# First stage of an eight-core transformer kernel: four batches weighed on GpSimd, the core's own rows turned behind the shifts, the quotient on VectorE in whole rows

## The chip, the cores and the metric

The kernel runs on all 8 cores of one Trainium2 chip, every core with the same program on other rows. The time is the device time of the slowest core, in microseconds (us). A core has TensorE (matrix products and transposes, written PE in the profile), VectorE (DVE), ScalarE (ACT), GpSimd (POOL) and SyncE (SP), which issues most transfers. Each engine works through its own queue in order and waits on semaphores.

## What is computed

Four blocks of gated cross-attention and feed-forward work on x of 16 x 128 x 256. The change touches the first cross-attention (a WKV recurrence over 128 time steps, with the normalized x as keys and the context as values), the rounding of the first feed-forward (fp8 steps) next to it, and one instruction of the second cross-attention (retention).

```python
def _wkv(time_decay, time_first, k, v):        # scanned over the time steps
    w, u = -exp(time_decay), time_first
    ww = u + kt
    q = maximum(pp, ww)
    e1, e2 = exp(pp - q), exp(ww - q)
    y_t = (e1 * aa + e2 * vt) / (e1 * bb + e2)
    # aa, bb, pp: decayed sums of exp(k) v and of exp(k), and their maximum

x = x + tanh(g_xattn[0]) * _L0_xattn_ref(.., layernorm(x), ctx)     # _wkv
x = x + tanh(g_ffn[0])   * _L0_ffn_ref(layernorm(x), ..)            # both operands rounded to fp8, one product
x = x + tanh(g_xattn[1]) * _L1_xattn_ref(layernorm(x), ctx, ctx, ..)  # retention, a norm of its output, a gate
```

## The kernel before

A core owns 16 of the 128 time steps of all 16 batches: 256 rows, held as NT = 2 tiles of 128 rows by 256 channels (`g.x`). For the recurrence it needs the sums over all earlier time steps, and it computes them itself from the whole x (`xs`, 16 batches of 128 time steps by 256 channels, loaded in LOADS = 4 groups of BL = 4 batches).

`first_phase` (from line 212) does it so. VectorE takes statistics of each batch (`statistics`, `moments`, group by group). GpSimd computes the reciprocal root and the shift of each group (`scales_and_shifts(n)`, whose line 121 is the root and line 448 the shift; n = 4 is the group of the core's own rows). ScalarE writes `e` = exp of the normalized x, one instruction a batch (line 375), and then the own rows, normalized (`xn`, line 385). Each `e` is multiplied by `lag`, the decay by age: BY_POOL = 6 batches by GpSimd (`weigh` in its block, line 440), ten by VectorE in two instructions (`weigh(lo, hi)`, line 516). VectorE then multiplies by the context into `xs` (`times_v(n)`, line 521). `wait_weighed(eng, n)` makes an engine wait until group n is weighed, by whichever engine has it.

TensorE sums over time with a matrix of ones: `state_b(n)` adds group n of `e` to part 0 (the denominator's state), `state_a(n)` group n of `xs` to part 1 (the numerator's); eight matmul records each, line 626. `own_rows()` (line 620) transposes the own rows to channels by rows, and `k_made` lets ScalarE compute `e1` and `e2` (lines 395, 396). `transposed(part)` (line 643) turns a finished part, after ScalarE has copied it (lines 400, 409). TensorE takes all of this in one order written by hand, with `keep_busy(.., count)` between, 2 x count small products on ones whose result nobody reads (line 163, "fillers" in this text).

Then VectorE scans `sb` and `sa` (line 554), GpSimd adds `den` (line 470), ScalarE takes 1/den as exp(-ln den) into `rough` (lines 417, 420, one instruction a half of the channels, h = 0, 1), and the quotient is num x rough x (2 - den x rough): VectorE computes den x rough by halves (line 575), GpSimd num x rough by halves (`scaled`, line 474, semaphore `y_parts`), VectorE the rest (line 579). The steps of `e4m3_steps` (lines 138 to 141) round the fp8 weights `w_in`: the first two lie ahead of the quotient, the third (line 140) runs on VectorE while GpSimd computes the root of the fp8 norm (`beside` of `fp8_norm.on_vector`), the fourth later.

`retention_phase` is the next stage. GpSimd computes eight `experts_low` tiles (`lows`, line 874) in it, six early and two after `y_ready`. VectorE's `keys_done(b)` (line 796) is one instruction on 1024 columns per tile b, for a later stage; `keys_done(1)` stands ahead of the statistics of the retention's output (`bn_stats`, line 821). TensorE runs 60 fillers behind the products of line 941. ScalarE's `sum_sizes` (line 170) reads the `bit_raw` weights, which SP loads at line 362. Every stage is a block, and the engines meet at its end.

## Time and profile before

| | |
|---|---|
| median of 3 runs | 265.89 us (264.63 to 282.42) |
| the profiled execution | 266.82 us |
| its span on the slowest core, 7 | 264.8 us |
| spans of cores 0 to 6 | 264.7, 262.4, 261.8, 261.5, 261.2, 263.5, 261.1 us |
| busy on core 7 | TensorE 220.7 us (83%), VectorE 169.3 (64%), ScalarE 133.8 (51%), GpSimd 112.5 (42%) |
| read from memory | 27.90 MB |

The span reaches from the first to the last instruction of a core; the time of a run is some 2 us longer. A busy TensorE includes its fillers. The timeline lists instructions in order of time, and those of one kind that follow each other are merged into one line with their count.

### The profile page before, as it was taken

Reading aid. Unit: us, or ns where it says so; the run is one execution under the profiler, and the core shown is the slowest. Engines: PE = TensorE matmul, PEld = TensorE weight load, DVE = VectorE, ACT = ScalarE, POOL = GpSimd, SP = SyncE. Lnnn points to the kernel's source line nnn. Section 1 sums busy time; section 2 is a strip of 40 time slices with the busy share of each in tenths; the row PEclk is TensorE's granted clock in tenths of the full one; section 3 lists DMA queues with packets and bytes.
Section 4 is the critical chain, followed back from the end, with each engine's and each line's share of the span. In section 5 each row is a group of like instructions: output and inputs, shape, how many; then the busy total and the mean of one; then the engine's idle time right before and its main releaser. Section 6 shows DMA issues by size and latency. Waiting matters only on the chain. (4 is left out here: it accounts for less than half of the span.)

```text
span 264.8 us, 6634 instructions; the slowest of 8 cores (261.1 to 264.8 us)
## 1 busy us (share of the span) xinstructions
PE 220.7 (83%) x2663; PEld 191.0 (72%) x2663; DVE 169.3 (64%) x397; ACT 133.8 (51%) x279; POOL 112.5 (42%) x119
## 2 busy tenths in 40 slices
PE   0027999799989989999998988877799789997964
PEld 0025589787979979999988865545599768877742
DVE  0698578666635577555547868879525555666992
ACT  1393770387344476466424066678645246733711
POOL 1389141198510099788701099400100187004730
PEclk9999999999999999999999999999999999999985
DMA  5999999966330025730003800000000130000001
GB/s 101 300 352 338 314 326 339 340 196 214 119 123 0 2 65 179 225 128 2 0 2 86 318 0 4 2 0 2 0 2 0 44 138 4 2 2 2 2 0 40
DMA packets 9293, 28.57 MB, mean 108 GB/s; under 512 B 1390, under 2 KB 2542, under 8 KB 8240
## 3 DMA queue, kind: packets, MB, share of 16 engines
q1 hardware_dynamic: 9024, 27.33, 32.2%
q0 software_dynamic: 240, 0.83, 1.1%
q8 instruction: 21, 0.34, 0.5%
q14 instruction: 8, 0.07, 0.1%
HBM read 27.90 MB, written 0.26 MB: 106 GB/s over the span
## 5 line engine op out<-in xcount | busy, mean ns | idle before, releaser
L1234 POOL TENSOR_TENSOR experts_low<-ahead_moe_raw,experts_high 128x768 fp32r<-128x768 f32 x18 | 34.9, 1950 | 21.3 <-ACT experts_high L1202 21.3
L163 PE MATMUL wkv_ps_free<-all_ones_bf 128*128 128x128 bf16 x312 | 21.9, 234 | 13.6 <-POOL wkv_shift L448 13.6
L163 PEld LDWEIGHTS wkv_ps_free<-all_ones_bf 128*128 128x128 bf16 x312 | 20.1, 106 | 16.9 <-issue 16.8
L1506 DVE TENSOR_REDUCE ca_neg_max<-ca_ps_m 128x2 fp32r<-128x512 f32 x32 | 20.5, 685 | 3.4 <-PE ca_ps_m L1626 3.4
L1580 ACT ACTIVATE ca_prob<-ca_ps_s 128x512 f32<-128x512 f32 x32 | 16.5, 602 | 9.0 <-PE ca_ps_s L1647 8.3
L1275 DVE TENSOR_TENSOR moe_hid_l<-moe_hid,moe_hid_h 128x512 fp32r<-128x512 f32 x13 | 13.8, 1064 | 8.9 <-ACT moe_hid_h L1225 8.9
L1241 DVE TENSOR_TENSOR moe_silu<-moe_silu,moe_ps_u 128x512 f32<-128x512 f32 x13 | 8.9, 688 | 11.1 <-ACT moe_silu L1208 11.1
L874 POOL TENSOR_TENSOR experts_low<-ahead_moe_raw,experts_high 128x768 fp32r<-128x768 f32 x8 | 15.3, 1939 | 1.2 <-DVE ret_yn L832 1.0
L1335 PE MATMUL moe_ps_y<-experts_high,moe_hid_h 128*128 128x256 f32 x52 | 14.8, 285 | 0.6 <-DVE moe_hid_l L1275 0.6
L1314 PE MATMUL moe_ps_g<-experts_xh,experts_high 128*128 128x256 f32 x52 | 14.2, 294 | 1.3 <-POOL experts_low L1234 1.3
L1202 ACT CAST experts_high<-ahead_moe_raw 128x768 fp32r<-128x768 f32 x18 | 14.9, 830 | 0.4 <-PE moe_ps_y L1335 0.4
L1225 ACT CAST moe_hid_h<-moe_hid 128x512 fp32r<-128x512 f32 x13 | 8.1, 620 | 13.6 <-DVE moe_hid L1262 13.6
L1335 PE MATMUL moe_ps_y<-experts_low,moe_hid_h 128*128 128x256 f32 x52 | 14.7, 283 | 0.0
L1335 PE MATMUL moe_ps_y<-experts_high,moe_hid_l 128*128 128x256 f32 x52 | 14.7, 283 | 0.0
L1894 ACT ACTIVATE causal_prob<-causal_ps_s,causal_neg 128x128 f32<-128x128 f32 x32 | 11.3, 369 | 6.5 <-DVE causal_neg L1826 6.4
L1314 PE MATMUL moe_ps_g<-experts_xh,experts_low 128*128 128x256 f32 x52 | 13.6, 283 | 0.0
L1314 PE MATMUL moe_ps_u<-experts_xh,experts_high 128*128 128x256 f32 x52 | 13.6, 283 | 0.0
L1314 PE MATMUL moe_ps_u<-experts_xh,experts_low 128*128 128x256 f32 x52 | 13.6, 283 | 0.0
L1208 ACT ACTIVATE moe_silu<-moe_ps_g 128x512 f32<-128x512 f32 x13 | 7.8, 597 | 10.3 <-PE moe_ps_u L1314 10.3
L1647 PE MATMUL ca_ps_s<-ca_qs_max,all_kst 32*128 32x256 f32 x64 | 7.9, 324 | 5.4 <-ACT ca_prob L1580 5.4
L1314 PEld LDWEIGHTS moe_ps_g<-experts_xh,experts_high 128*128 128x128 f32 x52 | 9.9, 191 | 1.9 <-issue 1.0
L1801 POOL TENSOR_TENSOR causal_qbd<-causal_qt,all_causal_hmask 128x128 f32<-128x128 f32 x28 | 10.4, 409 | 2.1 <-ACT causal_qt L1878 2.1
(372 smaller groups left out, 674.7 us busy)
## 6 DMA issues: line engine op xcount, KB each, us to landing
ahead_moe_raw<-in_moe_w SPq DMA_DIRECT2D x13, 768.0 KB, 4.7
swi_w_swi_raw<-in_swi_w SPq DMA_DIRECT2D x1, 2304.0 KB, 9.8
wkv_xs<-in_x_all SPq DMA_DIRECT2D x4, 512.0 KB, 9.3
all_v<-in_ctx SPq DMA_DIRECT2D x2, 1024.0 KB, 13.9
all_vt<-in_ctx_t SPq DMA_DIRECT2D x1, 2048.0 KB, 24.9
all_bit_wq<-in_ca_k SPq DMA_DIRECT2D x1, 1024.0 KB, 17.8
ahead_ret_pack<-in_ret_pack SPq DMA_DIRECT2D x1, 1024.0 KB, 19.6
all_bit_raw<-in_bit_gate_w SPq DMA_DIRECT2D x1, 1024.0 KB, 23.6
```

Of the source, the lines that this page charges most:

```text
L163: nc.tensor.matmul(bank[:, 0:P], g.ones_bf[:], g.ones_bf[:], start=True, stop=True)
L874: nc.gpsimd.tensor_tensor(g.low[:, t % RING], g.moe_raw[:, t % RAW], g.high[:, t % RING], ALU.subtract).then_inc(w_low, 1)
L1202: nc.scalar.copy(g.high[:, t % ring], g.moe_raw[:, t % RAW]).then_inc(high_ready, 1)
L1234: nc.gpsimd.tensor_tensor(g.low[:, t % ring], g.moe_raw[:, t % RAW], g.high[:, t % ring], ALU.subtract).then_inc(low_ready, 1)
L1241: nc.vector.tensor_tensor(silu[:, p % 2], silu[:, p % 2], ps_u[p % 2][:], ALU.mult).then_inc(prod_ready, 1)
L1275: nc.vector.tensor_tensor(hid_l[:, p % 2], hid[:, p % 2], hid_h[:, p % 2], ALU.subtract).then_inc(hid_l_ready, 1)
L1314: ins = nc.tensor.matmul(dst[:, cols], wt[:, t % ring, at], xt[:, h], start=(m == 0), stop=(m == 3 * CH - 1))
L1335: ins = nc.tensor.matmul(ps_y[:, r], ht[:, p % 2, at], wt[:, t % ring, 2 * C:3 * C], start=(t == 0 and m == 0 and r == 0), stop=(t == tile ...
L1506: nc.vector.tensor_reduce(neg_max[:, u % 2, :, m, MAXROW:MAXROW + 1], ps_m[(NBLK * u + m) % 3][:], AX.X, ALU.max, negate=True).then_inc(ma ...
L1580: nc.scalar.activation(prob[:, u % 3, m], ps_s[e % 3][:], ACT.Exp).then_inc(s_taken, 1)
L1801: ins = eng.tensor_tensor(qbd[:, b, h], qt[:, h, b].rearrange("p (o t) -> p o t", o=1).to_broadcast([P, HH, TO]), hmask[:].rearrange("p (i ...
L1894: nc.scalar.activation(prob[:, n % 2, i], ps_s[n % 2][:, i], ACT.Exp, bias=neg[:, u:u + 1], accum_out=total[:, u:u + 1]).then_inc(prob_rea ...
```

## The change

On GpSimd, BY_POOL goes from 6 to 4, batches 0, 1 and 2 are weighed in one go after the shifts of group 1, and batch 3 after those of group 2. VectorE weighs batches 4 to 11 in one instruction and multiplies groups 0 and 1 by the context before it weighs the last group. TensorE waits for the shifts of group 3 after part 0's first product, runs 20 fillers (32 before) and turns the own rows there; the sums of parts 0 and 1 follow in another order with other fillers between. The reciprocal's exponential is one instruction over both halves. VectorE computes both products of the quotient over both halves, `y_parts` goes, and the third rounding step of the weights moves ahead of them. In the retention, `keys_done(1)` moves behind the normalization of the output.

```diff
--- before.py
+++ after.py
@@ -309,7 +309,6 @@
     ones_ready = ph.sem("ones_ready")
     key_parts = ph.sem("key_parts")
     w_scaled = ph.sem("w_scaled")
-    y_parts = ph.sem("y_parts")
     product_ready = ph.sem("product_ready")
     chain = ph.sem("chain")
     q_ready = ph.sem("q_ready")
@@ -325,7 +324,7 @@
 
     PARTS = [range(n * BL, (n + 1) * BL) for n in range(LOADS)] + [range(B, B + NT)]
 
-    BY_POOL = 6
+    BY_POOL = BL
 
     def wait_weighed(eng, n):
 
@@ -415,9 +414,8 @@
             for h in range(CH):
                 act.wait_ge(den_ready, h + 1)
                 nc.scalar.activation(rough[:, h], den[:, h], ACT.Ln).then_inc(log_ready, 1)
-            for h in range(CH):
-                act.wait_ge(log_ready, h + 2)
-                nc.scalar.activation(rough[:, h], rough[:, h], ACT.Exp, scale=-1.0).then_inc(rough_ready, 1)
+            act.wait_ge(log_ready, CH + 1)
+            nc.scalar.activation(rough[:], rough[:], ACT.Exp, scale=-1.0).then_inc(rough_ready, 1)
             act.wait_ge(kv_loaded, 16)
             for b in range(NT):
                 nc.scalar.activation(g.kst[:, b], kin[:, b], ACT.Identity, scale=g.pick[:, 1:2]).then_inc(key_parts, 1)
@@ -451,12 +449,11 @@
             scales_and_shifts(0)
             scales_and_shifts(1)
             pool.wait_ge(lag_ready, 1)
-            weigh(0, 1)
+            weigh(0, 1, 2)
             scales_and_shifts(2)
-            weigh(2)
+            weigh(3)
             scales_and_shifts(3)
             scales_and_shifts(4)
-            weigh(*range(3, BY_POOL))
             nc.gpsimd.dma_start(g.ca_sel[:], a["ca_sel"]).then_inc(g.ca_sel_loaded, 16)
             pool.wait_ge(late_loaded, 16)
             nc.gpsimd.tensor_scalar(first_v[:], vt[:, :, :, 0], first, None, ALU.mult).then_inc(first_v_ready, 1)
@@ -468,10 +465,6 @@
             for h in range(CH):
                 pool.wait_ge(scanned, h + 1)
                 nc.gpsimd.tensor_tensor(den[:, h], e2[:, h], sb[:, h, :, 0:TO], ALU.add).then_inc(den_ready, 1)
-            for h in range(CH):
-                pool.wait_ge(sums_done, CH + h + 1)
-                pool.wait_ge(rough_ready, h + 1)
-                nc.gpsimd.tensor_tensor(scaled[:, h], num[:, h], rough[:, h], ALU.mult).then_inc(y_parts, 1)
             fp8_norm.on_gpsimd(nc, pool, g)
             pool.wait_ge(first_added, 2)
             pool.wait_ge(den_ready, CH)
@@ -531,10 +524,10 @@
             const.on(nc.vector.tensor_tensor(ch[:, 4], decay_in[:, 1], ch[:, 2], ALU.subtract))
             const.on(nc.vector.reciprocal(inv[:], scales))
             const.on(nc.vector.tensor_copy(g.ident_bf[:], ident))
-            weigh(BY_POOL, 3 * BL)
+            weigh(BL, 3 * BL)
             times_v(0)
+            times_v(1)
             weigh(3 * BL, B)
-            times_v(1)
             times_v(2)
             times_v(3)
             dve.wait_ge(late_loaded, 16)
@@ -569,13 +562,14 @@
             to_fp8 = e4m3_steps(nc, g.fp8_wq[:], w_in, w_power[:])
             rounding = Steps(dve, fp8_steps)
             rounding(to_fp8[0]())
-            rounding.on(to_fp8[1]())
+            rounding(to_fp8[1]())
+            rounding(to_fp8[2]())
+            dve.wait_ge(rough_ready, 1)
+            nc.vector.tensor_tensor(den[:], den[:], rough[:], ALU.mult).then_inc(product_ready, 1)
+            dve.wait_ge(sums_done, 2 * CH)
+            nc.vector.tensor_tensor(scaled[:], num[:], rough[:], ALU.mult).then_inc(product_ready, 1)
+            dve.wait_ge(product_ready, 2)
             for h in range(CH):
-                dve.wait_ge(rough_ready, h + 1)
-                nc.vector.tensor_tensor(den[:, h], den[:, h], rough[:, h], ALU.mult).then_inc(product_ready, 1)
-            for h in range(CH):
-                dve.wait_ge(product_ready, h + 1)
-                dve.wait_ge(y_parts, h + 1)
                 nc.vector.scalar_tensor_tensor(num[:, h], den[:, h], 2.0, scaled[:, h], ALU.subtract,
                                                ALU.mult).then_inc(y_ready, 1)
             rounding.on(nc.vector.tensor_tensor(g.fp8_factor[:], inv[:, 0:1], inv[:, 1:2], ALU.mult))
@@ -585,7 +579,6 @@
             dve.wait_ge(stats_done, NT)
             dve.wait_ge(fp8_steps, rounding.n)
             fp8_norm.on_vector(nc, dve, beside=[
-                lambda: rounding.on(to_fp8[2]()),
                 lambda: rounding.on(nc.vector.tensor_tensor(g.fp8_factor[:], g.fp8_factor[:], g.gates[:, 4:5],
                                                             ALU.mult))])
 
@@ -647,16 +640,16 @@
             pe.wait_ge(shift_ready, 2)
             keep_busy(nc, g, ps_free[:], 8)
             state_b(0)
-            keep_busy(nc, g, ps_free[:], 16)
+            pe.wait_ge(shift_ready, LOADS)
+            keep_busy(nc, g, ps_free[:], 10)
+            own_rows()
+            state_b(1)
             state_b(2)
-            keep_busy(nc, g, ps_free[:], 2)
-            own_rows()
             state_a(0)
-            state_b(1)
-            keep_busy(nc, g, ps_free[:], 4)
+            keep_busy(nc, g, ps_free[:], 6)
+            state_a(1)
+            keep_busy(nc, g, ps_free[:], 6)
             state_b(3).then_inc(sum_b_made, 1)
-            keep_busy(nc, g, ps_free[:], 4)
-            state_a(1)
             keep_busy(nc, g, ps_free[:], 4)
             transposed(0).then_inc(state_b_made, 1)
             state_a(2)
@@ -815,7 +808,6 @@
             dve.wait_ge(ut_made, 2)
             nc.vector.tensor_copy(*turned(1)).then_inc(ut1_ready, 1)
             dve.wait_ge(w_parts, 2 * NT)
-            keys_done(1)
             for r in range(NT):
                 dve.wait_ge(o_made, r + 1)
                 nc.vector.bn_stats(ostats[:, r], ps_o[r]).then_inc(o_stats, 1)
@@ -831,6 +823,7 @@
                 dve.wait_ge(centred, r + 1)
                 nc.vector.scalar_tensor_tensor(yn[:, r], yn[:, r], onorm.rstd[:, r:r + 1], w_beta[:, r], ALU.mult,
                                                ALU.add).then_inc(y_ready, 1)
+            keys_done(1)
             for r in range(NT):
                 dve.wait_ge(z_made, r + 1)
                 add_tile(nc, dve, g, r, ps_z[r], g.gates[:, 1:2], x_done, stats_done)
```

## Rows read from the trace of the kernel before

**Rows 1.** Timeline of core 7, GpSimd: start us, us, engine, line, operation, out and in, count.

```profile
13.39 1.42 POOL L440 TENSOR_TENSOR wkv_e<-wkv_e,wkv_lag 128x256 f32<-128x256 f32 x2
...
15.05 1.01 POOL L121 TENSOR_TENSOR wkv_rstd<-wkv_var,all_minus_half 128x4 f32<-128x4 f32 x1 [0.24 <-DVE wkv_var L504]
...
18.36 0.20 POOL L448 TENSOR_TENSOR wkv_shift<-wkv_minus_mean,wkv_rstd 128x4 f32<-128x4 f32 x1
18.52 0.70 POOL L121 TENSOR_TENSOR wkv_rstd<-wkv_var,all_minus_half 128x2 f32<-128x2 f32 x1
19.29 1.35 POOL L448 TENSOR_TENSOR wkv_shift<-wkv_minus_mean,wkv_rstd 128x2 f32<-128x2 f32 x1
20.61 3.07 POOL L440 TENSOR_TENSOR wkv_e<-wkv_e,wkv_lag 128x256 f32<-128x256 f32 x3
```

**Rows 2.** VectorE, core 7: a timeline row, and one instruction's duration in ns.

```profile
18.84 1.75 DVE L516 TENSOR_TENSOR wkv_e<-wkv_e,wkv_lag 128x1536 f32<-128x1536 f32 x1
...
L521 DVE TENSOR_TENSOR wkv_xs<-wkv_e,all_v x1: 1212/1212/1212, 24.7 to 24.7; 128x1024 f32<-128x1024 f32 x1
```

**Rows 3.** Timeline of core 7, TensorE, 22 to 32 us.

```profile
22.39 3.59 PE L163 MATMUL wkv_ps_free<-all_ones_bf 128*128 128x128 bf16 x32
...
25.92 1.08 PE L626 MATMUL wkv_ps_sum<-wkv_e,wkv_pack 128*32 128x256 f32 x8
...
27.34 0.69 PE L620 MATMUL wkv_ps_k<-all_ident,wkv_num 128*128 128x128 f32 x4
...
29.51 0.64 PE L626 MATMUL wkv_ps_sum<-wkv_e,wkv_pack 128*32 128x256 f32 x8
...
31.67 0.57 PE L643 MATMUL wkv_ps_state<-all_ident,wkv_sums 128*128 128x16 f32 x4
```

**Rows 4.** Timeline of core 7, ScalarE's own rows, VectorE's first scans.

```profile
20.68 1.09 ACT L385 ACTIVATE wkv_num<-all_x,wkv_shift,wkv_rstd 128x256 f32<-128x256 f32 x2
...
32.70 1.34 DVE L554 TENSOR_TENSOR_SCAN wkv_sb<-wkv_decay,wkv_e 128x272 f32<-128x272 f32 x2
```

**Rows 5.** Timeline of core 4, the same 32 fillers.

```profile
21.09 2.78 PE L163 MATMUL wkv_ps_free<-all_ones_bf 128*128 128x128 bf16 x32
```

**Rows 6.** Timeline of core 7, the quotient and the fp8 norm.

```profile
37.44 0.72 ACT L420 ACTIVATE wkv_rough<-wkv_rough 128x256 f32<-128x256 f32 x2
37.83 0.43 DVE L139 TENSOR_SCALAR wkv_w_power<-wkv_w_power 128x512 f32<-128x512 f32 x1
...
39.92 0.75 DVE L579 SCALAR_TENSOR_TENSOR wkv_num<-wkv_den,wkv_scaled 128x256 f32<-128x256 f32 x2
...
43.20 0.68 DVE L140 TENSOR_TENSOR wkv_late<-wkv_late,wkv_w_power 128x512 f32<-128x512 f32 x1
43.44 1.03 POOL L121 TENSOR_TENSOR fp_rstd<-fp_var,all_minus_half 128x2 f32<-128x2 f32 x1 [3.73 <-DVE fp_var L111]
```

**Rows 7.** Retention on core 7: timeline, and the third low part alone in ns.

```profile
56.38 2.03 DVE L796 SCALAR_TENSOR_TENSOR all_kst<-all_bit_wq,all_pick,all_kst 128x1024 fp32r<-128x1024 f32 x1
...
L874 POOL TENSOR_TENSOR experts_low<-ahead_moe_raw,experts_high x1: 2801/2801/2801, 57.3 to 57.3; 128x768 fp32r<-128x768 f32 x1
...
64.85 1.66 DVE L796 SCALAR_TENSOR_TENSOR all_kst<-all_bit_wq,all_pick,all_kst 128x1024 fp32r<-128x1024 f32 x1
65.92 3.51 PE L163 MATMUL ret_ps_bank<-all_ones_bf 128*128 128x128 bf16 x60
69.59 3.58 POOL L874 TENSOR_TENSOR experts_low<-ahead_moe_raw,experts_high 128x768 fp32r<-128x768 f32 x2 [0.99 <-DVE ret_yn L832]
...
74.01 1.28 ACT L1050 ACT_TABLE_LOAD   x1 [3.60 <-PEq L776]
```

**Rows 8.** Second load of the bit weights: issue, KB and us to landing, reader.

```profile
36.02 0.76 SPq L362 DMA_DIRECT2D all_bit_raw<-in_bit_val_w  x1
...
all_bit_raw<-in_bit_val_w SPq DMA_DIRECT2D x1, 1024.0 KB, 20.4
...
59.68 1.91 ACT L170 ACTIVATE all_bit_wq<-all_bit_raw 128x2048 bf16<-128x2048 f32 x1
```

## The prediction

> **What bounds the kernel now.** The whole change lies in the first 75 of 264.8 us, so I read the timeline of core 7 (the slowest) from 8 to 75 us, engine by engine, then single instructions where the timeline merges them. The page's chain of waits covers only the last few per cent of the span and says nothing here. The busy shares don't either: each engine idles for another one in turn.
>
> The reader is to see three things. First, GpSimd. Its helpers `scales_and_shifts(n)` stand in one queue with its weighing of batches: 0.71 us a batch [rows 1]. The shift of the own rows, an instruction on 2 elements, took 1.35 us and ended at 20.64, 0.05 after VectorE's product of six batches (18.84 to 20.59); an instruction on 4 elements of the same kind took 0.20 [rows 1, 2]. So a GpSimd instruction that comes while VectorE works on two SBUF operands waits for its end.
>
> Second, TensorE. It works through its queue in order, and from 22.39 that order sets the pace: 32 fillers, the product of part 2, 4 fillers, and only at 27.34 the transposes of the own rows, though ScalarE had written those rows by 21.77 [rows 3, 4]. They end at 28.03, and the scans of the denominator start at 32.70, 0.42 after the transposed state sums that TensorE began at 31.67 have been scaled [rows 3, 4]. What ends last before those scans is TensorE, not VectorE.
>
> Third, TensorE's pace. The profile grants 1.00 throughout, but an f32 product of eight takes 1.08 us at 25.92 and 0.64 at 29.51, and 32 fillers take 3.59 us (112 ns each), the time of the 1.2 GHz level; the later ones are at the 2.4 GHz level [rows 3]. On core 4 the same 32 take 2.78 [rows 5]: 0.81 saved at 54 ns each is 15 fillers at the upper level, so its pace changed about 2 us into them. On core 7 it changed after 26.9, some 5.6 us after its work resumed at 21.4. The slowest core is one of those where it came late.
>
> **First stage, step by step (core 7).**
> *GpSimd.* The three batches now weighed together end at 13.39 + 3 x 0.71 = 15.5; the reciprocal root of group 2 began at 15.05 before [rows 1]. So shifts 2 come 0.5 late, shifts 3 (18.56) at about 18.85, as batch 3 fits before them. Batches 4 and 5 leave GpSimd (the last three ended at 23.7 [rows 1]).
> *VectorE.* It takes eight batches in one instruction. 1024 elements take 1.21 alone and 1536 take 1.75 [rows 2], which is 1.04 ns each, so 2048 take 2.28. Its third group of exponentials ends 0.5 later: start 18.95, end 21.25. Behind it stand times_v(0), times_v(1), the last four batches, times_v(2), times_v(3): 5 x 1.17 (start to start) ends at 27.1 against about 28.2. This is not on the path.
> *Own rows.* Their shift comes while the eight batches run and is held to 21.3 (20.64 before: 0.66 late). ScalarE needs 1.09 for both [rows 4]: 22.4. TensorE has done its 20 fillers (18.9 to 21.1) and waits. The transposes, 0.69 at the low pace [rows 3], follow the rows and end at 22.9 against 28.0. The exponentials of the turned keys then end near 24.6, hidden under TensorE's queue, which the path now follows.
> *TensorE's queue after that:* five products and two runs of 12 fillers, the last product giving `sum_b_made`. Start to start a product is 1.01 low and 0.58 high (25.92 to 26.93, 29.51 to 30.09, the gaps of the rows around them), 12 fillers 1.4 and 0.8 [rows 3]. High throughout: 5 x 0.58 + 1.6 = 4.5, end 27.4. Low throughout: 5 x 1.01 + 2.8 = 7.85, end 30.75. These are the two bounds. Continuous work begins at 22.0; core 4 and core 7 say that the pace changes 3 to 6 us after work resumes, so at 25 to 28. The slowest core counts, so I take 26.9: three products low (25.9), a filler run of 1.1, then 0.58 + 0.8 + 0.58, end 29.0.
> *From there to the scans.* Before it took 32.70 - 30.15 = 2.55, with part 1's product and 8 fillers (1.13) between. Now 4 fillers stand there, and the copy of 0.4 needs that time: 2.55 - 0.97 = 1.58. Scans at 30.55, 2.15 earlier. The numerator's half keeps its distance, since the two products and fillers behind are the same. Term: **-2.15**, bounds -3.7 (high throughout; about -3.3 if only the first product is low) and -0.4.
> Queues: GpSimd's own transfer of the selection matrix, behind the weighing, is issued some 2 us earlier, SP's queue is untouched.
>
> **Quotient.** Before, VectorE ends its second rounding step at 38.26 and the exponentials end at 38.16, so the products start at once; the last step ends at 39.92 + 0.75 = 40.67 [rows 6]. Now the third rounding step comes ahead of them: 38.33 + 0.68 = 39.0, and two products over 512 columns (the same shape, 0.68 [rows 6], no GpSimd beside them) and 0.75 end at 39.07 + 1.36 + 0.05 + 0.75 = 41.23. That is 0.56 later: the exponential is ready at about 38.2 either way and the rounding step is now what is late. Where that step was, it lay under GpSimd's reciprocal root (43.44, 1.03 us for 2 columns; 0.70 where nothing ran beside it [rows 1, 6]), so 0.33 comes back. Term: **+0.2**; bounds 0 (the products overlap more) and +0.6 (the root still takes 1.03).
>
> **Retention: keys_done(1) moved.** Removed ahead of the statistics it frees up to 0.5 us there (it ran 64.85 to 66.51 [rows 7]). But TensorE's 60 fillers from 65.92 last to 69.4 [rows 7], and the transposes stand behind them: 0.1 at most arrives. At its new place it starts at about 69.05, just ahead of GpSimd's two last low parts, which the same event starts (69.59 before, 3.58 for two [rows 7]). Row by row: the third low part took 2.80 where the others take 1.81, and it was issued at 57.35 while the first keys_done (56.38 to 58.41) still ran [rows 7]; it waited 1.0 for it. So the two low parts start at 69.05 + 1.66 = 70.7 and end at 74.3, not 73.17. The next stage starts 0.85 after the last engine (74.01 [rows 7]), and GpSimd would be last by 1.1. VectorE itself has 0.7 us to spare before its first addition. Term: **+1.1**; bounds -0.1 (GpSimd is not held) and +1.5 (VectorE slowed to 2.03, as the first one).
>
> A rule is weighed here. The row shows that GpSimd waits fully for VectorE, but that VectorE beside a running GpSimd instruction is only slowed: the first keys_done began at 56.38 beside the second low part and took 2.03 instead of 1.66 [rows 7]. The Trainium skill (SBUF — State Buffer, terms at its head) calls the port pair that both use an exclusive lock under which the loser blocks fully. By that rule VectorE's eight batches could not start beside the root of the own rows (18.8 to 19.5), and own rows and all behind would be 0.5 later: a sum of -0.35 instead of -0.85.
>
> **The sum.** -2.15 + 0.2 + 1.1 = -0.85 us. The profiled run took 266.82 (span 264.8), so 266.0; the median of the runs shown is 0.9 lower, 265.89, so **265.1**.
>
> **The rivals.**
> *Early clock.* The 20 fillers and part 0 from 17.6 on already bring the upper level, on the two slow cores too. For it: core 4's 3 us. Against: 0.9 us idle between them and the own rows. Scans 3.3 earlier: -2.0, 263.9.
> *GpSimd isn't held* by keys_done(1), or the stage's end hides it: -2.15 + 0.2 - 0.1 = -2.05, 263.8. Against it: the 2.80.
> *Slower: the low pace lasts to the end of TensorE's seven groups.* In this case the term is -0.4 and the sum +0.9, 266.8. It decides from a pace change at about 28.5 on: each further 1 us of low pace costs 0.43 (1 - 4.5 / 7.85), and past that point the gain no longer pays the 1.3 of the other two edits. For it: core 7 was low for 5.6 us of unbroken work.
> *VectorE waits for GpSimd's root,* which delays the own rows by 0.5: -0.35, 265.5. Against it: the six batches began at 18.84 beside such a root (18.52, 0.70) and still took 1.75, on the line through 1.21 [rows 1, 2]. That is the rule above.
> *The bit weights arrive too late.* ScalarE's second sum of sizes starts at 59.68, the load it reads lands at 36.02 + 20.4 = 56.4 [rows 8]: 3.3 us of slack, and 0.5 more before the copy behind it. A shift of over 3.8 is lost there, and even the upper bound of the first stage (3.7 - 0.2) stays below it; mine is 2. It bites if the same load lands over 1.8 later than here, us for us: 3 us late gives 266.3.
>
> **Chances.** Forecast 0.40, early clock 0.18, not held 0.12, low pace to the end 0.20, VectorE waits 0.05, late weights 0.05. The range of 262.6 to 267.6 takes in the first two rivals with some spread (early clock and not held together would give -3.2, 262.7) and, above, the slower one with the +1.5. About 2% (5.3 us) is what a measurement of this kernel can tell from no change. No single case reaches it on either side: faster 0.05, same 0.91, slower 0.04.
>
> **What would show it.** Right: own-row transposes ending near 22.9, the shift of the own rows ending with VectorE's eight batches, the scans at 30 to 31, the third rounding step right ahead of the products and a root of 0.70, one low part of about 3.4 us (1.6 held) near the end of retention, and the stage after it 1.1 later against the statistics than before. Wrong: a pace change before 24 or after 28.5, both low parts at 1.81, or an idle ScalarE ahead of the second sum of sizes.

## The result, and the profile after

The changed kernel takes 264.58 us (median of 20 runs) where the kernel before takes 265.83 in the same comparison. The ratio is 0.9953, with a 95% interval of 0.9938 to 0.9968: a small gain of about 1.25 us (0.85 to 1.65), below the 2% line. The forecast was 265.1, from a sum of -0.85. The profiled execution took 264.37 us, its span is 262.5, and core 0 is the slowest.

Spans and clocks of some cores after, from the view of the cores:

```profile
core 0: 262.5 us, clock 1.000
core 1: 260.1 us, clock 0.985
core 2: 260.3 us, clock 0.997
core 3: 261.5 us, clock 0.984
```

The first stage on core 0, from its timeline (start us, us, engine, line, operation, count, idle before and who ended it). It answers to [rows 1] to [rows 4]; the line numbers in this file are up to 7 lower.

```profile
17.40 1.08 PE L619 MATMUL wkv_ps_sum<-wkv_e,wkv_pack 128*32 128x256 f32 x8 [2.30 <-POOL wkv_e L438]
18.70 0.20 POOL L446 TENSOR_TENSOR wkv_shift<-wkv_minus_mean,wkv_rstd 128x4 f32<-128x4 f32 x1
18.86 0.70 POOL L121 TENSOR_TENSOR wkv_rstd<-wkv_var,all_minus_half 128x2 f32<-128x2 f32 x1
18.96 2.31 PE L163 MATMUL wkv_ps_free<-all_ones_bf 128*128 128x128 bf16 x20 [0.48 <-POOL wkv_shift L446]
19.18 2.28 DVE L509 TENSOR_TENSOR wkv_e<-wkv_e,wkv_lag 128x2048 f32<-128x2048 f32 x1
19.63 1.88 POOL L446 TENSOR_TENSOR wkv_shift<-wkv_minus_mean,wkv_rstd 128x2 f32<-128x2 f32 x1
21.55 1.09 ACT L384 ACTIVATE wkv_num<-all_x,wkv_shift,wkv_rstd 128x256 f32<-128x256 f32 x2 [0.53 <-POOL wkv_shift L446]
22.29 1.09 PE L613 MATMUL wkv_ps_k<-all_ident,wkv_num 128*128 128x128 f32 x4 [1.02 <-ACT wkv_num L384]
23.31 1.94 PE L619 MATMUL wkv_ps_sum<-wkv_e,wkv_pack 128*32 128x256 f32 x16
25.02 1.08 PE L619 MATMUL wkv_ps_sum<-wkv_xs,wkv_pack 128*32 128x256 f32 x8
26.03 1.46 PE L163 MATMUL wkv_ps_free<-all_ones_bf 128*128 128x128 bf16 x12
27.43 0.64 PE L619 MATMUL wkv_ps_sum<-wkv_xs,wkv_pack 128*32 128x256 f32 x8
...
28.77 0.64 PE L619 MATMUL wkv_ps_sum<-wkv_e,wkv_pack 128*32 128x256 f32 x8
29.90 0.62 PE L636 MATMUL wkv_ps_state<-all_ident,wkv_sums 128*128 128x16 f32 x4
30.98 1.34 DVE L547 TENSOR_TENSOR_SCAN wkv_sb<-wkv_decay,wkv_e 128x272 f32<-128x272 f32 x2
```

The shift of the own rows came beside VectorE's eight batches (19.18 to 21.46) and ended with them, at 21.51. The transposes end at 23.38 instead of 28.03, the low pace lasts to about 27.4, and the scans of the denominator start at 30.98 instead of 32.70. Low and high pace are TensorE's two levels, 1.2 and 2.4 GHz: a filler takes 112 ns or 54 ns.

The trace keeps one record for each change of the granted clock, and the first, the rise to full clock, stands at 27.4 on this core and at 27.5 on core 7 of the kernel before. Ahead of this first record the views print 1.00, because no record stands there; the 1.00 over low-pace work in the prediction is such a reading.

The quotient and the fp8 norm on the same core (for [rows 6]):

```profile
33.75 1.34 DVE L547 TENSOR_TENSOR_SCAN wkv_sa<-wkv_decay,wkv_e1v 128x272 f32<-128x272 f32 x2 [1.43 <-ACT wkv_e1v L412]
...
35.72 0.63 ACT L418 ACTIVATE wkv_rough<-wkv_rough 128x512 f32<-128x512 f32 x1
36.57 0.69 DVE L140 TENSOR_TENSOR wkv_late<-wkv_late,wkv_w_power 128x512 f32<-128x512 f32 x1
37.30 0.69 DVE L568 TENSOR_TENSOR wkv_den<-wkv_den,wkv_rough 128x512 f32<-128x512 f32 x1
37.91 0.68 DVE L570 TENSOR_TENSOR wkv_scaled<-wkv_num,wkv_rough 128x512 f32<-128x512 f32 x1
38.63 0.76 DVE L573 SCALAR_TENSOR_TENSOR wkv_num<-wkv_den,wkv_scaled 128x256 f32<-128x256 f32 x2
42.15 0.72 POOL L121 TENSOR_TENSOR fp_rstd<-fp_var,all_minus_half 128x2 f32<-128x2 f32 x1 [8.72 <-DVE fp_var L111]
```

The third rounding step (36.57) is what the products wait for; the exponential was ready at 36.35. GpSimd's root takes 0.72 instead of 1.03.

Retention on the same core (for [rows 7]):

```profile
50.23 0.69 POOL L121 TENSOR_TENSOR ret_rstd<-ret_var,all_minus_half 128x2 f32<-128x2 f32 x1
...
64.04 3.51 PE L163 MATMUL ret_ps_bank<-all_ones_bf 128*128 128x128 bf16 x60
67.10 1.28 DVE L789 SCALAR_TENSOR_TENSOR all_kst<-all_bit_wq,all_pick,all_kst 128x1024 fp32r<-128x1024 f32 x1
67.27 4.55 POOL L867 TENSOR_TENSOR experts_low<-ahead_moe_raw,experts_high 128x768 fp32r<-128x768 f32 x2 [0.99 <-DVE ret_yn L824]
72.69 1.28 ACT L1043 ACT_TABLE_LOAD   x1 [4.18 <-PEq L769]
```

The two late low parts take 4.55 instead of 3.58 and end at 71.82; the next stage starts 0.87 behind them, and 1.41 behind the last statistics (71.28). Before, it started 0.79 behind the last statistics (73.22 to 74.01).

From here on four distances are compared, each read on every core: from the end of shift group 3 to the denominator's scans (**to the scans**), from the numerator's scan to the end of the transposed quotient (**quotient**), from there to retention's statistics (**norm**), and from these to the next stage's start (**retention**).

| us | before | after |
|---|---|---|
| to the scans, slowest core (all cores) | 14.14 (12.6 to 14.1) | 12.08 (9.9 to 12.1) |
| quotient | 5.69 | 6.13 |
| norm | 9.99 | 9.67 |
| retention | 22.87 | 23.14 |
| start of the next stage, slowest core | 74.01 | 72.69 |

The changed stretch is thus worth -1.32 in these two executions, close to the -1.25 of the medians. (The shifts of group 3 came 0.34 later in the one of after, 18.90 for 18.56; counted from them, the stretch is 1.65 shorter.) The rest of the 2.3 us between the spans lies behind it and is not the change's (last section).

### The profile page after: what moved, and what is told of

Same layout as the page of the kernel before. It is cut to its first block and busy times, and to the rows that moved or that the text cites. A ratio compares the mean times of both kernels' runs of the same rounds, so it can differ in the third digit from the quotient of the medians.

```text
span 262.5 us, 6610 instructions; the slowest of 8 cores (260.1 to 262.5 us)
## 1 busy us (share of the span) xinstructions
PE 219.2 (83%) x2654; PEld 189.7 (72%) x2655; DVE 168.4 (64%) x397; ACT 133.7 (51%) x278; POOL 109.8 (42%) x115
## 5 line engine op out<-in xcount | busy, mean ns | idle before, releaser
L1227 POOL TENSOR_TENSOR experts_low<-ahead_moe_raw,experts_high 128x768 fp32r<-128x768 f32 x18 | 34.9, 1949 | 21.3 <-ACT experts_high L1195 21.3
L163 PE MATMUL wkv_ps_free<-all_ones_bf 128*128 128x128 bf16 x304 | 21.1, 234 | 13.7 <-POOL wkv_shift L446 13.7
L163 PEld LDWEIGHTS wkv_ps_free<-all_ones_bf 128*128 128x128 bf16 x304 | 19.5, 105 | 16.6 <-issue 15.3
L867 POOL TENSOR_TENSOR experts_low<-ahead_moe_raw,experts_high 128x768 fp32r<-128x768 f32 x8 | 16.3, 2060 | 1.2 <-DVE ret_yn L824 1.0
L1234 DVE TENSOR_TENSOR moe_silu<-moe_silu,moe_ps_u 128x512 f32<-128x512 f32 x13 | 8.9, 687 | 11.2 <-ACT moe_silu L1201 11.2
L1218 ACT CAST moe_hid_h<-moe_hid 128x512 fp32r<-128x512 f32 x13 | 8.1, 620 | 13.6 <-DVE moe_hid L1255 13.6
L1887 ACT ACTIVATE causal_prob<-causal_ps_s,causal_neg 128x128 f32<-128x128 f32 x32 | 11.3, 369 | 6.5 <-DVE causal_neg L1819 6.4
L1307 PE MATMUL moe_ps_g<-experts_xh,experts_low 128*128 128x256 f32 x52 | 13.6, 283 | 0.0
L1307 PE MATMUL moe_ps_u<-experts_xh,experts_low 128*128 128x256 f32 x52 | 13.6, 283 | 0.0
L1307 PE MATMUL moe_ps_u<-experts_xh,experts_high 128*128 128x256 f32 x52 | 13.6, 283 | 0.0
L1794 POOL TENSOR_TENSOR causal_qbd<-causal_qt,all_causal_hmask 128x128 f32<-128x128 f32 x28 | 10.5, 410 | 2.1 <-ACT causal_qt L1871 2.1
## 6 DMA issues: line engine op xcount, KB each, us to landing
all_v<-in_ctx SPq DMA_DIRECT2D x2, 1024.0 KB, 13.6
all_bit_raw<-in_bit_gate_w SPq DMA_DIRECT2D x1, 1024.0 KB, 23.6
```

Of the source, the lines that this page charges most:

```text
L163: nc.tensor.matmul(bank[:, 0:P], g.ones_bf[:], g.ones_bf[:], start=True, stop=True)
L867: nc.gpsimd.tensor_tensor(g.low[:, t % RING], g.moe_raw[:, t % RAW], g.high[:, t % RING], ALU.subtract).then_inc(w_low, 1)
L1227: nc.gpsimd.tensor_tensor(g.low[:, t % ring], g.moe_raw[:, t % RAW], g.high[:, t % ring], ALU.subtract).then_inc(low_ready, 1)
L1234: nc.vector.tensor_tensor(silu[:, p % 2], silu[:, p % 2], ps_u[p % 2][:], ALU.mult).then_inc(prod_ready, 1)
L1307: ins = nc.tensor.matmul(dst[:, cols], wt[:, t % ring, at], xt[:, h], start=(m == 0), stop=(m == 3 * CH - 1))
L1794: ins = eng.tensor_tensor(qbd[:, b, h], qt[:, h, b].rearrange("p (o t) -> p o t", o=1).to_broadcast([P, HH, TO]), hmask[:].rearrange("p (i ...
```

## The experiments

They take the change apart: which edit brings the gain, which gives some back, and what sets TensorE's pace. Ratios are against the kernel before; 95% intervals in brackets.

**keys_done(1) back ahead of the statistics, the rest as after.**

```diff
             dve.wait_ge(w_parts, 2 * NT)
+            keys_done(1)
...
                                                ALU.add).then_inc(y_ready, 1)
-            keys_done(1)
```

> The changed kernel with keys_done(1) back ahead of the retention's statistics. My theory: at its new place it holds the first of GpSimd's two last low parts (they took 4.55 us for two in the changed kernel, 3.58 before), and GpSimd then ends the stage last. Back at its old place: two low parts in 3.6, the next stage 0.8 us after the last statistics instead of 1.41, statistics themselves not later because TensorE's 60 fillers stand ahead of the transposes; 0.6 us faster than the changed kernel, so about 1.9 us (0.7%) faster than before. Rival (the stage's end hides GpSimd, and the move gained what it freed at the statistics): the same time as the changed kernel or 0.4 us slower, ratio to before 0.995 to 0.997.

Measured: 263.42, 0.9919 [0.9894, 0.9944]. The low parts take 3.58 again, the next stage starts 0.8 behind the statistics, and retention is 22.55 on the five cores that wait for no load: 0.6 less than after. The last statistics come 21.76 behind retention's first on core 0 where they came 21.73 in the changed kernel, so the move itself brought nothing there. And 22.55 is 0.35 less than the 22.9 of before, which keys_done doesn't explain.

**Third rounding step back beside the norm.**

```diff
-            rounding(to_fp8[1]())
-            rounding(to_fp8[2]())
+            rounding.on(to_fp8[1]())
...
             fp8_norm.on_vector(nc, dve, beside=[
+                lambda: rounding.on(to_fp8[2]()),
```

> The changed kernel with the third rounding step back beside GpSimd's root. My theory: the two whole-row products then start right behind the exponential, 0.7 us earlier, and the root is slowed from 0.72 to 1.03 again: the distance from the first numerator scan to the end of the transposes of y falls from 6.13 to about 5.5, the next 9.64 rise to 9.95, net 0.35 us faster than the changed kernel, some 0.6% faster than before. Rival (the exponential, not the rounding step, is last ahead of the products): the distance stays at 6.1 and the kernel loses 0.3 us against the changed one.

Measured: 263.87, 0.9941 [0.9918, 0.9964]. Timeline of core 0:

```profile
33.70 0.43 DVE L139 TENSOR_SCALAR wkv_w_power<-wkv_w_power 128x512 f32<-128x512 f32 x1
34.04 0.68 DVE L567 TENSOR_TENSOR wkv_den<-wkv_den,wkv_rough 128x512 f32<-128x512 f32 x1
...
38.66 0.68 DVE L140 TENSOR_TENSOR wkv_late<-wkv_late,wkv_w_power 128x512 f32<-128x512 f32 x1
38.89 1.03 POOL L121 TENSOR_TENSOR fp_rstd<-fp_var,all_minus_half 128x2 f32<-128x2 f32 x1 [7.87 <-DVE fp_var L111]
```

The quotient takes 5.28 and the norm 9.98. So whole rows alone save 0.41 against before (5.69), the third step ahead of them costs 0.85, and the root under it returns 0.31. Five of its eight cores had a retention of 23.6 to 24.3 instead of 23.1, which eats most of that in the time (see the bit weights below).

**First stage alone: quotient and keys_done as before.** The diff is against the changed kernel, in part.

```diff
-            act.wait_ge(log_ready, CH + 1)
-            nc.scalar.activation(rough[:], rough[:], ACT.Exp, scale=-1.0).then_inc(rough_ready, 1)
+            for h in range(CH):
+                act.wait_ge(log_ready, h + 2)
+                nc.scalar.activation(rough[:, h], rough[:, h], ACT.Exp, scale=-1.0).then_inc(rough_ready, 1)
...
+                nc.gpsimd.tensor_tensor(scaled[:, h], num[:, h], rough[:, h], ALU.mult).then_inc(y_parts, 1)
```

> Only the first-stage part of the change: weighing and TensorE's order as changed, quotient (GpSimd's halves, two exponentials, third rounding step beside the root) and keys_done(1) as before. My theory: the whole gain lies in this part, and the other two cost 0.1 and 0.6 us: about 0.7 us faster than the changed kernel, 2.0 us (0.75%) faster than before, distance from first numerator scan to the end of the transposes of y 5.7. Rival (quotient in whole rows is part of the gain): slower than the changed kernel by 0.3 us or more, above 0.996.

Measured: 263.43, 0.9911 [0.988, 0.9942]. To the scans 11.05 to 12.03, quotient 5.70, norm 9.98, retention 22.55 on all eight cores. By the distances, the first stage is the whole gain, and the 0.35 of retention belongs to it.

**28 fillers ahead of the own rows instead of 20** (`keep_busy` issues twice its count).

```diff
             pe.wait_ge(shift_ready, LOADS)
-            keep_busy(nc, g, ps_free[:], 10)
+            keep_busy(nc, g, ps_free[:], 14)
             own_rows()
```

> The changed kernel with 28 instead of 20 fillers ahead of the own rows' transposes, which closes TensorE's idle stretch of 1.0 us there and delays nothing at the lower pace (28 x 0.112 = 3.1 us, 18.96 to 22.1). My theory: the lower pace lasts until TensorE has worked without a break for long enough, and the idle stretch is what kept it low to 24 to 27 us on six of the eight cores; without it the pace changes on all cores by about 24, denominator scans 10.5 us after the shifts of group 3 instead of 12.3 on the slowest core (28.0 to 29.5 us in place of 30.98), and about 1 us faster than the changed kernel. Rival (the change of pace comes at a moment of its own and a 1 us break doesn't matter): the same spread of paces over the cores as in the changed kernel, same time within 0.3 us.

Measured: 263.04, 0.9907 [0.9878, 0.9936]. Timeline of core 0, one of the two latest in the changed kernel:

```profile
17.62 2.89 PE L163 MATMUL wkv_ps_free<-all_ones_bf 128*128 128x128 bf16 x28 [0.48 <-POOL wkv_shift L446]
20.95 0.84 PE L613 MATMUL wkv_ps_k<-all_ident,wkv_num 128*128 128x128 f32 x4 [0.44 <-ACT wkv_num L384]
21.72 1.07 PE L619 MATMUL wkv_ps_sum<-wkv_e,wkv_pack 128*32 128x256 f32 x16
22.61 0.61 PE L619 MATMUL wkv_ps_sum<-wkv_xs,wkv_pack 128*32 128x256 f32 x8
```

The idle time before the own rows is 0.44 instead of 1.02 (0.13 to 0.71 on the eight cores), and the first two products take 1.07 instead of 1.94. To the scans takes 9.92 on six cores, 9.84 on one and 10.40 on one; after had 9.92 on two cores and 11.2 to 12.1 on six. But retention grew to 24.7 to 25.1 on four cores. Core 7, ScalarE:

```profile
57.49 1.91 ACT L170 ACTIVATE all_bit_wq<-all_bit_raw 128x2048 bf16<-128x2048 f32 x1 [3.06 <-DMA all_bit_raw<-in_bit_val_w]
```

The load was issued at 35.96 and took 21.5, close to the 36.02 and 20.4 of [rows 8]; the stage had moved ahead of it.

**The new order of TensorE's queue alone, on the kernel before.**

```diff
             state_b(0)
-            keep_busy(nc, g, ps_free[:], 16)
+            pe.wait_ge(shift_ready, LOADS)
+            keep_busy(nc, g, ps_free[:], 10)
+            own_rows()
+            state_b(1)
...
```

> The kernel before with TensorE's changed order alone (BY_POOL = 6, quotient and keys_done as before). My theory: part 0's first product still waits for GpSimd's fourth batch, some 2.8 us after the shifts of group 3, and 20 fillers (2.3 us) follow it, so the own rows are turned only about 6.2 us after the shifts of group 3 (8.7 before, 3.6 in the changed kernel); denominator scans 12.3 to 13.3 us after those shifts (12.6 to 14.1 before, 9.9 to 12.1 changed): about 0.7 us faster than before. Rival (the order is the whole gain): scans within 0.5 us of the changed kernel's distance, ratio 0.992 like the run of the first stage alone.

Measured: 265.07, 0.9982 [0.996, 1.0004]. To the scans 12.1 to 13.6 (before 12.6 to 14.1), all else as before: the order alone brings at most 1 us, and by the interval perhaps nothing.

**The new sharing of the weighing alone, on the kernel before.**

```diff
-    BY_POOL = 6
+    BY_POOL = BL
...
-            weigh(0, 1)
+            weigh(0, 1, 2)
             scales_and_shifts(2)
-            weigh(2)
+            weigh(3)
             scales_and_shifts(3)
             scales_and_shifts(4)
-            weigh(*range(3, BY_POOL))
...
-            weigh(BY_POOL, 3 * BL)
+            weigh(BL, 3 * BL)
             times_v(0)
+            times_v(1)
             weigh(3 * BL, B)
-            times_v(1)
```

> The kernel before with the changed weighing alone (GpSimd four batches, VectorE eight in one instruction), TensorE's order with its 32 fillers, quotient and keys_done as before. My theory: part 0's first product comes about 1.2 us before the shifts of group 3 and the 32 fillers follow it without a break, so the pace has changed before the own rows are turned on every core, about 5 us after those shifts; denominator scans 10.2 to 10.8 us after them with no spread between the cores: as fast as the first stage alone (ratio 0.990 to 0.993), or faster on the slowest core. Rival (TensorE's order is what the gain comes from): scans 12 us or more after the shifts, ratio 0.997 or above.

Measured: 263.01, 0.9887 [0.9856, 0.9919]. Timeline of core 0:

```profile
16.85 3.59 PE L163 MATMUL wkv_ps_free<-all_ones_bf 128*128 128x128 bf16 x32
...
20.37 0.66 PE L625 MATMUL wkv_ps_sum<-wkv_e,wkv_pack 128*32 128x256 f32 x8
...
21.20 0.61 PE L619 MATMUL wkv_ps_k<-all_ident,wkv_num 128*128 128x128 f32 x4
```

In the kernel before, the same 32 fillers started only at 22.39, since part 0's first product waited for the fourth batch, which GpSimd weighed behind the shifts. Timeline of before, core 7:

```profile
21.38 1.08 PE L626 MATMUL wkv_ps_sum<-wkv_e,wkv_pack 128*32 128x256 f32 x8 [5.93 <-POOL wkv_e L440]
```

With the new sharing that product starts 1.5 us ahead of the end of shift group 3, not 2.8 behind it. The next product comes straight behind the 32 fillers and at the high pace. To the scans takes 9.81 to 9.84 on all eight cores, less than the 10.2 to 10.8 expected and 1.2 to 2.2 less than with the new order of TensorE's queue beside it (the first stage alone). These few lines of the diff bring the whole gain and more than the full change keeps; the time doesn't tell this run from the first stage alone, as some cores again wait for the bit weights, core 5 twice:

```profile
53.69 1.91 ACT L170 ACTIVATE all_bit_wq<-all_bit_raw 128x2048 bf16<-128x2048 f32 x1 [1.89 <-DMA all_bit_raw<-in_bit_gate_w]
...
57.73 1.91 ACT L170 ACTIVATE all_bit_wq<-all_bit_raw 128x2048 bf16<-128x2048 f32 x1 [2.04 <-DMA all_bit_raw<-in_bit_val_w]
```

**No fillers ahead of the own rows.**

```diff
-            keep_busy(nc, g, ps_free[:], 10)
             own_rows()
```

> The changed kernel without the 20 fillers ahead of the own rows. My theory (pace follows unbroken work): TensorE is idle 2.6 us or more ahead of the own rows on every core, no core changes its pace before them, denominator scans 11 to 12.5 us after the shifts of group 3 on all cores, 0.3 to 0.6 us slower than the changed kernel. Rival (the change of pace comes at a moment of its own): the same distances as with them, 9.9 on a few cores and up to 12.1 on others, same time.

Measured: 264.58, 0.9959 [0.994, 0.9978]. To the scans 11.3 to 12.4, on no core 9.9, as the theory has it. That alone would prove little: the first stage alone, with its 20 fillers, had no core at 9.9 either. The expected loss of 0.3 to 0.6 us doesn't show in the time; the slowest core was late already (12.1 in the changed kernel, 12.4 here).

**28 fillers, and the second sum of sizes too behind the copies that TensorE waits for.**

```diff
-            for n in range(2):
-                sum_sizes(nc, act, g, n)
+            sum_sizes(nc, act, g, 0)
+            split(range(RING - LATE_LOWS, RING))
...
-            split(range(RING - LATE_LOWS, RING))
-            sum_sizes(nc, act, g, 2)
+            for n in (1, 2):
+                sum_sizes(nc, act, g, n)
```

> The run with 28 fillers, and ScalarE's second sum of sizes moved behind the copies of the turned product (the last two high parts go ahead of them in its place). My theory: with 28 fillers the retention starts early enough that this sum waits for its load (3.06 us of idle time on one core) and holds the copy behind it, which is where a third of the first stage's gain goes on most cores: the retention took 24.7 to 25.1 us on four cores there and 23.1 on the undisturbed ones. Now 23.1 on all cores, ScalarE without a wait for bit_raw ahead of the copies, and 0.5 to 1.5 us faster than with 28 fillers alone. Rival (the wait is hidden or comes back behind the copies): same time within 0.3 us.

Measured: 262.62, 0.9882 [0.9853, 0.9911]. To the scans 9.9 to 10.5. Retention is 23.09 to 23.14 on all eight cores: one sum still waits 0.69 for its load, on core 4, but nothing that others need stands behind it in time.

**All that helped: 28 fillers, keys_done(1) and the third step back, every sum of sizes behind the late splits.** The second kernel is the same with TensorE's old order.

```diff
-            for n in range(2):
-                sum_sizes(nc, act, g, n)
+            split(range(RING - LATE_LOWS, RING))
+            sum_sizes(nc, act, g, 0)
...
```

> The changed kernel with what the runs so far point to: 28 fillers, third rounding step beside the root, keys_done(1) at its old place, and in the retention all high parts ahead of ScalarE's first sum of sizes, the other two sums behind the copies. My theory (the four gains are of different stretches and add up on every core): denominator scans 9.9 to 10.2 us after the shifts of group 3, 5.3 from the numerator scan to the end of y, 9.97 to the retention, which takes 22.5: at most 48 us from those shifts to the next stage on each core, 3.5 to 4.2 us faster than before, ratio 0.984 to 0.987. Rival (what comes earlier than some 46 us is taken by loads again): retention over 23 us on several cores and ratio 0.988 or above, as with the fillers alone.

> The same, with TensorE's old order and its 32 fillers in place of the changed order. My theory (with the changed weighing either order keeps TensorE at work and VectorE's products end last): scans 9.8 us after the shifts of group 3, the numerator's 2.25 to 2.75 behind them, all else as in the other run of this pair: the same ratio within 0.1%. Rival (the changed order is needed): 0.2% slower or more.

Measured: 261.29, 0.9848 [0.9823, 0.9873], and 261.7, 0.9846 [0.9821, 0.9871]. To the scans 9.92 to 10.18 and 9.81 to 9.84, quotient 5.28 to 5.37, norm 9.97, retention 22.53 to 22.59 on every core of both. This version beats both kernels, by 4.0 and about 2.8 us. In the time, TensorE's order makes no difference that these runs could tell (each ratio is known to 0.66 us); from shift group 3 to the next stage, the old order takes 49.9 to 50.2 us and the new one 50.5 to 50.8.

**VectorE waits for the shift of the own rows before it takes the eight batches.**

```diff
+            dve.wait_ge(shift_ready, LOADS + 1)
             weigh(BL, 3 * BL)
```

> The changed kernel with VectorE's product of eight batches waiting for the own rows' shift, so that GpSimd does not meet it. My theory (GpSimd is held by VectorE's instruction on two SBUF operands): the shift takes 0.2 us in place of 1.88 and ends 1.7 us earlier; the own rows come 0.4 us earlier at most, since ScalarE ends its exponentials only then, and VectorE's products and the scans behind them come 0.7 to 0.9 later: scans no earlier than 10.7 us after the shifts of group 3 on any core. Rival (the long shift is GpSimd's own cost): it still takes over 1.3 us.

A single run, which says nothing of the time: 262.6. Timeline of core 2:

```profile
18.74 0.20 POOL L446 TENSOR_TENSOR wkv_shift<-wkv_minus_mean,wkv_rstd 128x2 f32<-128x2 f32 x1
```

The shift takes 0.20 instead of 1.88 and ends 0.9 behind shift group 3 instead of 2.6. The own rows gain only 0.6 of this (transposes from 2.8 behind group 3 instead of 3.4), because ScalarE's last exponentials then stand before them. To the scans takes 10.5 to 10.8; no core earlier than 10.7 had been expected. TensorE's idle time ahead of the own rows is 0.37 to 0.57 here with the same 20 fillers, and the two products behind them take 1.07 to 1.53 us on six cores, where the changed kernel has 1.94 on six.

## Why the prediction was right, and where it missed

The direction and the size class held, and most of the mechanism: the path, what TensorE waits for, the late rounding step, the held low part. Two terms were mis-sized in opposite directions, one was not foreseen, and the reading that VectorE is only slowed beside GpSimd was wrong. By terms on the slowest core: first stage -1.72 for -2.15, quotient and norm +0.12 for +0.2, retention +0.27 for +1.1. That makes -1.33 for -0.85. That the forecast of 265.1 came within 0.5 of 264.58 is in part luck, as the misses of 0.43 and 0.83 partly cancel.

- **GpSimd and VectorE.** Shifts 3 ended at 18.90 for 18.85; the eight batches took 2.28 as worked out and started 0.23 later; the own shift ended with them, at 21.51 for 21.3.
- **Own rows.** The transposes ended at 23.38 for 22.9. Half of it is the later shift. The other half is a wrong price: 0.69 was called "at the low pace", but in [rows 3] they run at 27.34, after the pace had changed at 26.9. At the low pace they take 1.09. This term failed in the first stage. From there on the working held: 6.03 for 6.1 to the last product, 1.57 for 1.58 to the scans, 30.98 for 30.55.
- **Which edit.** The prediction prices the new sharing and the new order of TensorE's queue together and puts the order first ("that order sets the pace"). The runs take them apart: the sharing alone brings the whole gain (scans at 9.8 on every core), the order alone at most 1 us, and on top of the sharing it makes the scans 1.2 to 2.2 us later, by its break ahead of the own rows.
- **Pace.** Forecast to change at 26.9, it changed at about 27.4 on the slowest core, between filler run and product. The reason given, unbroken work, is borne out by the clock records of all runs. Counted from the end of shift group 3, the four kernels with 20 fillers and a break of 1.0 us at 3.4 have the clock rise either by 2.5, on seven of their 32 cores, or at 6.2 to 8.5, on 25. Without fillers, a break of 3.8 us, it rises at 6.7 or later on all eight. With 28 fillers it rises at 1.8 to 5.1 on all 24 cores, and with the old order of 32, behind the new sharing, at 1.5 to 4.6 on all 16. The run with the early shift points to the break and not the count: it has 20 fillers and a break of about 0.4 us, and five of its eight cores rise at 4.0 to 4.8, where the others with 20 have none. What places the rise within these ranges is open. The rival of the early clock was true of cores 1 and 2, not of the slowest. The low pace to the end came true on no core.
- **Quotient.** +0.44 for 0.56 and -0.32 for -0.33. The step named as late next, the third rounding step, is shown by putting it back (5.28). That the two products start 0.61 apart for the 0.68 assumed is a part of the difference.
- **Retention, mis-sized.** That GpSimd is held is right. The price was taken from the 1.66 of [rows 7], but that instruction had itself waited, for a low part of GpSimd that ended at 65.42. At its new place keys_done takes 1.28, and the low parts came 0.17 into it: 0.97 held, not 1.6. The statistics gained nothing from the move, as said: 21.73 and 21.76 with and without it. The next stage starts 0.62 later against them, not 1.1. This term was mis-sized most.
- **The 0.35 nobody had.** GpSimd's root at the start of retention stood idle for 0.41 in the kernel before. Timeline of before, core 7:

```profile
52.17 0.69 POOL L121 TENSOR_TENSOR ret_rstd<-ret_var,all_minus_half 128x2 f32<-128x2 f32 x1 [0.41 <-issue]
```

It does the same with the new queue order alone (0.40), and not after, nor with the weighing alone. So it goes with GpSimd's shorter program; why is open.

- **VectorE waits for GpSimd's root** (0.05): false. The eight batches began at 19.18, in the middle of the root (18.86 to 19.56), and took 2.28, no longer than on the line of [rows 2]; begun behind the root and the shift, in the last run, they took 2.29. But VectorE does wait for longer GpSimd instructions, and "only slowed" misreads [rows 7]. Low parts and keys_done, two on core 7 of before, then both on core 1 of the second combined kernel:

```profile
L874 POOL TENSOR_TENSOR experts_low<-ahead_moe_raw,experts_high x1: 1812/1812/1812, 55.5 to 55.5; 128x768 fp32r<-128x768 f32 x1
L874 POOL TENSOR_TENSOR experts_low<-ahead_moe_raw,experts_high x1: 1812/1812/1812, 63.6 to 63.6; 128x768 fp32r<-128x768 f32 x1
...
L867 POOL TENSOR_TENSOR experts_low<-ahead_moe_raw,experts_high x1: 1822/1822/1822, 57.0 to 57.0; 128x768 fp32r<-128x768 f32 x1
L789 DVE SCALAR_TENSOR_TENSOR all_kst<-all_bit_wq,all_pick,all_kst x1: 1440/1440/1440, 58.5 to 58.5; 128x1024 fp32r<-128x1024 f32 x1
```

On every core of every run, keys_done ends 1.08 to 1.09 us behind the low part that it met, whether 0.95, 0.57 or 0.36 us of that were left: it takes 2.03, 1.66 or 1.44 us, and 1.28 where it meets none. So it waits for the end, and the third low part (2.80) then waits for it. By the Trainium skill (SBUF — State Buffer, terms at its head), the loser of the shared port pair is blocked fully. The trace agrees for GpSimd (1.88 us for 2 elements, 4.55 for two low parts) and for VectorE beside the low parts, and not for VectorE beside the root.

- **Late bit weights** (0.05): mis-weighed. In the changed kernel it already bites on core 2, which is not the last:

```profile
56.86 1.91 ACT L170 ACTIVATE all_bit_wq<-all_bit_raw 128x2048 bf16<-128x2048 f32 x1 [2.44 <-DMA all_bit_raw<-in_bit_val_w]
```

Its retention takes 24.31 for 23.1. The prediction read the slack of 3.3 on core 7 alone and let the load stand still. On core 2 it was issued at 32.53 before and at 35.06 after; the sum that reads it would have come 3.2 earlier than before. With the early pace, the slack is gone on half of the cores, and that is what kept the 28 fillers from their full worth.

- **Slips of the working.** In [rows 4] the scans start right behind the scaling (32.28 to 32.67), not 0.42 behind its end. What stands ahead of `transposed(0)` are 8 fillers, not 4; the 1.58 came true all the same. By the prediction's own 0.43 per us, the gain stops paying from a pace change at 28.9 on, not 28.5.

## What to carry to other kernels

Ahead of TensorE's first real work after a pause, size the fillers so that they last until its operand is there: a gap of 1 us here cost up to 2 us. Look first for what holds up its first product: the new sharing of the weighing did more here than the new order of the queue. A duration is a price only for the conditions under which it was read: ask which pace held, and whether another engine ran beside it. Before a stage is shortened, read on every core, the earliest too, when the loads that the next stage reads were issued and landed; put what reads a late load behind the work that others wait for.

## What the runs showed of the hardware that was not expected

- VectorE and GpSimd hold each other up both ways: keys_done (128 x 1024) takes 1.28 us alone and up to 2.04 when it meets a low part of GpSimd, always ending 1.08 to 1.09 behind it. GpSimd's root on 2 columns did not hold up VectorE's eight batches.
- A GpSimd instruction on 2 elements takes 0.20, 1.35 or 1.88 us, by how much of VectorE's product is left when it comes.
- The end of the kernel has two lengths. From the next stage's start to the end, cores with a mean granted clock of 1.00 need 189.8 us (before core 1: 72.54 to 262.4; after core 0: 72.69 to 262.5), those with 0.983 to 0.985 need 190.8 (before core 7: 74.01 to 264.8; after core 1: 69.35 to 260.1). Up to 258.95, every VectorE instruction on core 7 of before stands as far behind the next stage's start as on core 1, within 0.02 us; the last one, at 261.66, comes 1.01 later. The granted clock fell to 0.50, the lower level, at 256.2 on core 7 and at 263.7 on core 1. Windows of before core 7 and of after core 0 (stretch, length, busy us of the five engines with counts, granted clock, DMA share, GB/s):

```profile
258.00:262.00 4.00, 2.92 (x16) 1.80 (x16) 1.74 (x6) 1.07 (x2) 0.00 (x0) 0.50 0.10 33
```

```profile
258.00:262.00 4.00, 1.05 (x8) 0.63 (x8) 0.56 (x2) 0.61 (x2) 0.00 (x0) 1.00 0.19 66
```

Which cores it meets differs from run to run. It is why the spans of the two profiles differ by 2.3 us and the medians by 1.25.
